# Last feed-forward of a two-layer decoder: another order of blocks and final products, output in three parts

### What is the reference?

```python
def _layernorm(x, axis=-1, eps=1e-05):
    m = jnp.mean(x, axis=axis, keepdims=True)
    v = jnp.var(x, axis=axis, keepdims=True)
    return (x - m) / jnp.sqrt(v + eps)

def _L1_ffn_ref(x, gate_w, Wg, Wu, Wd):       # 8 experts, K = 128: every token of a batch row
    logits = jnp.einsum('bsd,de->bse', x, gate_w)
    affinity = jax.nn.softmax(logits, axis=-1)
    affinity_T = jnp.transpose(affinity, (0, 2, 1))
    gating, index = jax.lax.top_k(affinity_T, K)
    x_sel = x[b_idx, index]
    g = jnp.einsum('bekd,edi->beki', x_sel, Wg)
    u = jnp.einsum('bekd,edi->beki', x_sel, Wu)
    h = jax.nn.silu(g) * u
    out = jnp.einsum('beki,eid->bekd', h, Wd)
    contrib = out * gating[..., None]
    return jnp.zeros_like(x).at[b_idx, index].add(contrib)

...
x = _layernorm(x + _L1_xattn_ref(...), axis=-1)
x = _layernorm(x + _L1_ffn_ref(x, ...), axis=-1)
return x
```

### What was edited?

The first four blocks run in the order (0, 0), (1, 0), (0, 1), (1, 1). The first of the added ones, (1, 0), is issued between the transposition of xT's second half and the wait for its copy. The softmax of the experts' weights moves from behind the second block to behind the third. The last down products run in the order of `LAST_SUMS`: expert 6 half 0, expert 7 half 0, expert 6 half 1, expert 7 rows 4 and 5, expert 7 rows 6 and 7 (these into bank 0). Norm and output go in three parts of 4, 2 and 2 rows; ACT norms the first part as R times rstd plus a shift that POOL computes, DVE the other two.

```diff
--- before.py
+++ after.py
@@ -191,6 +191,11 @@
             + ["down3T", "up3T", "gate3T", "x2T.0"] + [f"hid.{t}.0" for t in range(4)] + ["x2T.1"] + [f"hid.{t}.1" for t in range(4)]
             + ["W5T", "k5.0", "xnT.0", "xnT.1", "router.0", "router.1", "srow.0", "srow.1", "v5.1", "xp.0"]
             + ["x4T.0", "q5.0", "q5.1", "x5T.0"])
+MOE_BLOCKS = [(0, 0), (1, 0), (0, 1), (1, 1)] + [(e, c) for e in range(2, E1) for c in range(2)]
+LAST_SUMS = [(E1 - 2, 0, HB), (E1 - 1, 0, HB), (E1 - 2, HB, B), (E1 - 1, HB, HB + 2), (E1 - 1, HB + 2, B)]
+SUM_BANKS = {part: 4 + (2 * part[0] + part[1] // HB) % 4 for part in itertools.product(range(E1), (0, HB))}
+SUM_BANKS[E1 - 1, HB + 2] = 0
+OUT_PARTS = [(0, HB), (HB, HB + 2), (HB + 2, B)]
 DVE_JOBS = (list(DVE_FIRST) + ["q2.0"]
             + ["logits8", "cexp", "cT", "up.0", "up.1", "up.2", "up.3", "v5.0", "k5.1", "scol"]
             + ["rank", "cumU", "xp.1", "xp.2", "dposA.0", "dposS.0", "dposA.1", "dl.0", "dposS.1", "dl.1", "x4T.1", "x5T.1", "logits6"])
@@ -435,7 +440,7 @@
     g8 = sb("g8", [8, 8]); m8 = sb("m8", [8, 1]); c8 = sb("c8", [8, 8]); t64 = sb("t64", [8, 8, 8]); e64 = sb("e64", [8, 8, 8])
     r8 = sb("r8", [8, 8]); c8w = sb("c8w", [8, G, 32]); euler = sb("euler", [8, 8]); cT = sb("cT", [128, 8]); cexp = sb("cexp", [128, 4, B])
 
-    aff = sb("aff", [128, B, E1]); am = sb("am", [128, B])
+    aff = sb("aff", [128, B, E1]); am = sb("am", [128, B]); out_shift = sb("out_shift", [128, HB]); out_shift_at = []
     hidE = [big[:, i * NI * B * T:(i + 1) * NI * B * T].rearrange("p (i n) -> p i n", i=NI) for i in range(2)]
     Wg6 = V2full[:, 0:E1 * IW].rearrange("p (e n) -> p e n", e=E1)
     Wu6 = V2full[:, E1 * IW:2 * E1 * IW].rearrange("p (e n) -> p e n", e=E1)
@@ -479,12 +484,11 @@
         sp.dma_start(Wg6, a["L1_ffn_Wg"].rearrange("e d n -> d e n")).then_inc(experts_loaded, 16)
         sp.dma_start(Wu6, a["L1_ffn_Wu"].rearrange("e d n -> d e n")).then_inc(experts_loaded, 16)
         sp.dma_start(Wd6, a["L1_ffn_Wd"].rearrange("e (i p) d -> p (e i) d", p=128)).then_inc(experts_loaded, 16)
-        for c in range(2):
-            sp.wait_ge(event("out_ready"), c + 1)
-            sp.dma_start(out.rearrange("b t d -> t b d")[:, c * HB:(c + 1) * HB, :],
-                         X[0][:, c * HB:(c + 1) * HB, :]).then_inc(stored, 16)
-
-        sp.wait_ge(stored, 32)
+        for n, (lo, hi) in enumerate(OUT_PARTS):
+            sp.wait_ge(event("last_out_ready" if n else "first_out_ready"), max(n, 1))
+            sp.dma_start(out.rearrange("b t d -> t b d")[:, lo:hi, :], X[0][:, lo:hi, :]).then_inc(stored, 16)
+
+        sp.wait_ge(stored, 16 * len(OUT_PARTS))
 
 
     @block.gpsimd
@@ -652,7 +656,14 @@
                 .then_inc(event("hC_ready"), 1)
         rstds()
         attention_pool(at5)
-        rstds()
+        normed = powers.n
+        for n, (lo, hi) in enumerate(OUT_PARTS):
+            pool.wait_ge(ln_var, normed + n + 1)
+            powers.then(P_.tensor_tensor(out=rstd[:, lo:hi], in0=ve[:, lo:hi], in1=neg_half[:, 0:hi - lo], op=ALU.pow))
+            if lo == 0:
+                step(P_.tensor_scalar(out=out_shift[:], in0=mv[:, lo:hi, 0], scalar1=-1.0, scalar2=None, op0=ALU.mult))
+                pool.wait_ge(ln_rstd, powers.n)
+                out_shift_at.append(powers.then(P_.tensor_tensor(out=out_shift[:], in0=out_shift[:], in1=rstd[:, lo:hi], op=ALU.mult)))
 
 
     @block.scalar
@@ -925,13 +936,17 @@
 
 
         for k in range(E1 * NI * 2):
-            if k == NI * 2:
+            if k == NI * 3:
                 dring.wait_copied(act, "logits6")
                 A_(aff[:], aff[:], ACT.Exp).then_inc(event("aff_exp"), 1)
             act.wait_ge(event("gate_ready"), k + 1)
             if k >= 4:
                 act.wait_ge(event("hidden_ready"), k - 3)
             A_(silu6[k % 4], PS[:, k % 2, :], ACT.Silu).then_inc(event("silu_ready"), 1)
+        act.wait_ge(ln_rstd, out_shift_at[0])
+        for b in range(HB):
+            ins = A_(X[0][:, b, :], R[:, b, :], ACT.Identity, scale=rstd[:, b:b + 1], bias=out_shift[:, b:b + 1])
+        ins.then_inc(event("first_out_ready"), 1)
 
 
     @block.vector
@@ -953,15 +968,18 @@
 
         var_sent = Count(ln_var)
 
-        def norm_stats(src, c):
-
-            for b in range(c * HB, (c + 1) * HB):
+        def norm_stats_of(src, lo, hi):
+
+            for b in range(lo, hi):
                 ins = V_.bn_stats(st[:, b, :], src[:, b, :])
             step(ins)
-            for b in range(c * HB, (c + 1) * HB):
+            for b in range(lo, hi):
                 ins = V_.bn_aggr(mv[:, b, :], st[:, b, :])
             step(ins)
-            var_sent.then(V_.tensor_scalar(ve[:, c * HB:(c + 1) * HB], mv[:, c * HB:(c + 1) * HB, 1], EPS, None, ALU.add))
+            var_sent.then(V_.tensor_scalar(ve[:, lo:hi], mv[:, lo:hi, 1], EPS, None, ALU.add))
+
+        def norm_stats(src, c):
+            norm_stats_of(src, c * HB, (c + 1) * HB)
 
         def norm_apply(src, dst, done, c):
 
@@ -1466,45 +1484,67 @@
 
         V_.tensor_copy(half(xT, 1), bank4(take("x5T.1"))).then_inc(dring.copied, 1)
         dve.wait_ge(at5.x_ready, B)
-        for e in range(E1 + 1):
-            if e < E1:
-                for k in range(NI * 2):
-                    n = e * NI * 2 + k
-                    c, i = k // NI, k % NI
-                    dve.wait_ge(event("up_ready"), n + 1)
-                    dve.wait_ge(event("silu_ready"), n + 1)
-                    if e >= 2:
-
-                        dve.wait_ge(event("down_ready"), 2 * (e - 1))
-                    V_.tensor_tensor(hidE[e % 2][:, i, c * 512:(c + 1) * 512], silu6[n % 4], PS[:, 2 + n % 2, :],
-                                     ALU.mult).then_inc(event("hidden_ready"), 1)
-            if e == 0:
-                i = take("logits6")
-                lg = PS[:, i, 0:B * E1].rearrange("p (b e) -> p b e", b=B)
-                step(V_.tensor_reduce(am[:], lg, axis=AX.X, op=ALU.max))
-                V_.tensor_tensor(aff[:], lg, wide(am[:], [128, B, E1]), ALU.subtract).then_inc(dring.copied, 1)
-                dve.wait_ge(dring.copied, dring.emptied)
-                dve.wait_ge(event("aff_exp"), 1)
-                step(V_.tensor_reduce(am[:], aff[:], axis=AX.X, op=ALU.add))
-                step(V_.reciprocal(am[:], am[:]))
-                step(V_.tensor_tensor(aff[:], aff[:], wide(am[:], [128, B, E1]), ALU.mult))
-            if e >= 1:
-                p = e - 1
-                for c in range(2):
-                    dve.wait_ge(event("down_ready"), 2 * p + c + 1)
-                    for b4 in range(HB):
-                        b = c * HB + b4
-                        if p >= 1:
-
-                            dve.wait_ge(event("summed"), B * (p - 1) + b + 1)
-                        V_.scalar_tensor_tensor(R[:, b, :], PS[:, 4 + (2 * p + c) % 4, b4 * D:(b4 + 1) * D],
-                                                aff[:, b, p:p + 1], (R if p else X[1])[:, b, :],
-                                                ALU.mult, ALU.add).then_inc(event("summed"), 1)
-                    if p == E1 - 1:
-                        dve.wait_ge(event("summed"), B * p + HB * (c + 1))
-                        norm_stats(R, c)
-        for c in range(2):
-            norm_apply(R, X[0], "out_ready", c)
+        summed_as = {}
+
+        def hidden6(m):
+            e, c = MOE_BLOCKS[m]
+            for i in range(NI):
+                n = m * NI + i
+                dve.wait_ge(event("up_ready"), n + 1)
+                dve.wait_ge(event("silu_ready"), n + 1)
+                if e >= 2:
+
+                    dve.wait_ge(event("down_ready"), 2 * (e - 1))
+                V_.tensor_tensor(hidE[e % 2][:, i, c * 512:(c + 1) * 512], silu6[n % 4], PS[:, 2 + n % 2, :],
+                                 ALU.mult).then_inc(event("hidden_ready"), 1)
+
+        def expert_weights():
+            i = take("logits6")
+            lg = PS[:, i, 0:B * E1].rearrange("p (b e) -> p b e", b=B)
+            step(V_.tensor_reduce(am[:], lg, axis=AX.X, op=ALU.max))
+            V_.tensor_tensor(aff[:], lg, wide(am[:], [128, B, E1]), ALU.subtract).then_inc(dring.copied, 1)
+            dve.wait_ge(dring.copied, dring.emptied)
+            dve.wait_ge(event("aff_exp"), 1)
+            step(V_.tensor_reduce(am[:], aff[:], axis=AX.X, op=ALU.add))
+            step(V_.reciprocal(am[:], am[:]))
+            step(V_.tensor_tensor(aff[:], aff[:], wide(am[:], [128, B, E1]), ALU.mult))
+
+        def expert_sum(p, lo, hi, downs):
+
+            dve.wait_ge(event("down_ready"), downs)
+            for b in range(lo, hi):
+                if p >= 1:
+
+                    dve.wait_ge(event("summed"), summed_as[p - 1, b])
+                summed_as[p, b] = len(summed_as) + 1
+                V_.scalar_tensor_tensor(R[:, b, :], PS[:, SUM_BANKS[p, lo], (b - lo) * D:(b - lo + 1) * D],
+                                        aff[:, b, p:p + 1], (R if p else X[1])[:, b, :],
```

(77 more changed lines are left out.)

### What does the profiler show before the change?

How to read it: one execution, slowest core, us unless ns; L and a number is a source line. 1 busy time by engine, 2 the same in 40 slices (tenths; PEclk the granted TensorE clock), 3 DMA queues, 4 the chain that set the end, 5 groups by cost and what they waited for, 6 DMA issues and landing times.

```text
span 388.1 us, 9573 instructions
## 1 busy us (share of the span) xinstructions
PE 354.7 (91%) x3793; PEld 237.8 (61%) x3793; DVE 277.1 (71%) x711; ACT 210.6 (54%) x427; POOL 145.3 (37%) x127
## 2 busy tenths in 40 slices
PE   4988888799989899989999998999998999999991
PEld 2655666467748465657777767466764566666671
DVE  6898787769758978887999977755765445454446
ACT  2855568775762629899999930144454521222210
POOL 5948972483451600077899951100111000000002
PEclk9999999999999999999999999999999999999997
DMA  6436100000000030412233420810000000000001
GB/s 171 90 73 32 10 3 1 4 2 3 3 2 0 3 18 2 128 41 90 82 117 104 106 12 3 279 49 3 2 5 2 0 0 0 2 1 0 2 0 54
DMA packets 36520, 14.52 MB, mean 37 GB/s; under 512 B 26164, under 2 KB 33773, under 8 KB 36477
## 3 DMA queue, kind: packets, MB, share of 16 engines
q1 hardware_dynamic: 35178, 13.21, 14.7%
q10 hardware_dynamic: 1299, 0.71, 0.6%
HBM read 12.63 MB, written 0.57 MB: 34 GB/s over the span
## 4 chain that ended last, share of the span: by engine, by line
PE 77%; DVE 12%; ACT 5%; issue 3%; POOL 1%; DMA 1%; POOLq 0%; DVEq 0%
PE PS L2058 10%; PE PS L2157 7%; PE PS L2161 7%; PE PS L2188 7%; PE PS L1634 6%; PE PS L1607 5%; PE PS L2045 5%; PE PS L1583 5%; DVE mxp L1069 4%; PE PS L1540 4%; PE PS L1850 2%; PE PS L1535 2%; PE PS L1546 2%; PE PS L1602 2%; PE PS L1645 2%
## 5 line engine op out<-in xcount | busy, mean ns | idle before, releaser
L695 ACT ACTIVATE att<-PS 103x384 f32<-103x384 f32 (+1 forms) x96 | 43.9, 527 | 33.2 <-PE PS L1613 33.2
L1069 DVE TENSOR_REDUCE mxp<-PS 128x4 f32<-128x308 f32 (+1 forms) x96 | 47.6, 539 | 19.8 <-PE PS L1583 19.6
L934 ACT ACTIVATE kM<-PS 128x512 f32<-128x512 f32 x32 | 19.1, 597 | 55.4 <-PE PS L2157 55.4
L538 POOL TENSOR_TENSOR rstd<-ve,neg_half 128x4 f32<-128x4 f32 x6 | 6.2, 1026 | 104.3 <-DVE ve L964 104.3
L1479 DVE TENSOR_TENSOR big<-kM,PS 128x512 f32<-128x512 f32 x32 | 21.9, 688 | 27.3 <-PE PS L2161 26.0
L1395 DVE TENSOR_TENSOR_SCAN big<-big,PS 128x768 f32<-128x768 f32 x22 | 38.2, 1746 | 2.5 <-PE PS L2045 2.2
L544 POOL TENSOR_TENSOR rstd<-ve,neg_half 128x1 f32<-128x1 f32 x24 | 14.3, 594 | 67.8 <-DVE ve L1005 67.8
L2157 PE MATMUL PS<-xT,V 128*128 128x512 f32 x64 | 33.0, 596 | 1.2 <-DVE xT L1467 0.8
L2161 PE MATMUL PS<-xT,V 128*128 128x512 f32 x64 | 32.7, 592 | 0.0
L2188 PEld LDWEIGHTS PS<-big 128*128 128x128 f32 x256 | 29.7, 192 | 3.3 <-issue 3.3
L2188 PE MATMUL PS<-big 128*128 128x128 f32 x256 | 29.7, 275 | 0.0
(11 more groups left out here) (361 smaller groups left out, 812.4 us busy)
## 6 DMA issues: line engine op xcount, KB each, us to landing
kM<-Cdram SPq DMA_DIRECT2D x6, 384.0 KB, 3.5
XH<-Cdram SPq DMA_DIRECT2D x5, 384.0 KB, 3.5
xT<-Cdram SPq DMA_DIRECT2D x5, 384.0 KB, 3.9
V<-in_L_ffn_Wg SPq DMA_DIRECT2D x1, 1024.0 KB, 5.9
V<-in_L_ffn_Wu SPq DMA_DIRECT2D x1, 1024.0 KB, 8.5
out_x<-X SPq DMA_DIRECT2D x2, 256.0 KB, 2.3
ctxN<-in_ctx ACTq DMA_DIRECT2D x1, 308.0 KB
X<-in_x SPq DMA_DIRECT2D x1, 256.0 KB, 3.6
```

Source lines behind the costliest of these rows:

```text
L695: A_((PTk if at.packed else PT)[0:at.kt, i % 2, g], bank4(at.bank("exp", i, g), at.kt)[:, 0:nt, :], ACT.Exp, scale=at.scale).then_inc(at.e ...
L1069: V_.tensor_reduce(mxp[:, b % 3, g, 0:J], PS[:, at.bank("max", b, g), 0:J * nk].rearrange("p (j k) -> p j k", j=J), axis=AX.X, op=ALU.max) ...
```

### How fast was the old version?

| | before |
|---|---|
| time, median of 3 runs | 391.08 us (389.5 to 392.7) |
| the profiled execution's own time | 389.95 us |
| its span | 388.1 us |
| busy: PE, DVE, ACT, POOL | 91%, 71%, 54%, 37% |
| granted TensorE clock | 0.995 |
| chain that ended last, by engine | PE 77%, DVE 12%, ACT 5%, issue 3%, POOL 1%, DMA 1% |
| chain, share of L2157, L2161, L2188 | 7% each |
| stores of the output | 2 of 256 KB each, 2.3 us from issue to landing |

### Faster or slower?

About level: a run takes 0.42% less time than it did.

| | before | after |
|---|---|---|
| time, median of 22 runs each | 390.85 us (389.31 to 392.75) | 389.2 us (387.8 to 390.94) |
| ratio of the times | | 0.9958 (95% interval 0.9943 to 0.9972) |
| the profiled execution's own time, its span | 389.95, 388.1 us | 390.94, 389.1 us |
| start of the stage's first gate product | 292.63 | 295.48 |
| from there to the end of the span | 95.47 | 93.62 |

A forecast was written before the change was run, and what follows sets the result against it. TensorE was taken to set the pace, with only the turn and the tail uncovered. 0.4 (turn) + 0.4 (statistics) + 0.3 (power) + 0.6 (rows) + 0.2 (store) = 1.9 us of 391.08, so 389.2 us, range 387.4 to 391.0.

The forecast's parts named there:

- two places that TensorE's work doesn't cover: Last feed-forward: TensorE sets the pace almost without a gap, except the turn into the stage and the tail behind its last product.
- The turn: Turn into the stage: one gate product of block (1, 0) partly fills TensorE's 0.78 us wait for VectorE's copy; 0.4 us gained.
- The move of the exponential: At the turn: the exponential moves past two more blocks and costs nothing, as TensorE has buffered work there.
- The first half's statistics under TensorE: Tail: the first half's norm statistics (1.50 us) run under TensorE's work; VectorE ends near 382.7 instead of 383.12, 0.4 us gained.
- The last power: Tail: the last power covers 2 columns instead of 4, about 0.75 us instead of 1.04; 0.3 us gained.
- The last rows: Tail: two rows of output instead of four remain behind the last power; 0.6 us gained.
- The last store: End of the tail: the last store is 128 KB instead of 256 KB; 0.2 us taken off its 2.3 us.
- The way to the other side: GpSimd's new steps take 1.5 us or more each, both later powers start over a microsecond late, stores bunch: kernel 392.3 us.
- ScalarE's four rows run beside this: Tail: ScalarE norms four rows alongside the other steps; no size given in the sum.

### Why was the prediction right, and where its terms were not?

The forecast was 389.2 us, 1.9 us less; the medians of 22 runs each say 390.85 and 389.2, a ratio of 0.9958 (0.9943 to 0.9972), and the traces 1.85 us from the start of the stage to the end. That the time was met to a tenth is partly luck: the forecast took 1.9 us off a first median of 391.08 us, and both were about 0.25 us too large. The main cause is what stands behind the last matrix product: the tail went from 8.44 to 6.86 us, 1.58 of the 1.85. The turn into the stage gave the other 0.26. The tail read 6.86, 6.89 and 6.86 us in three executions whose tail is that of the kernel after; that of the kernel before was read once.

**What bounds the stage.** The prediction put all the gain in two places that TensorE's work doesn't cover, the turn and the tail. That held: from the transposes of the second half to the last down product only the turn's 0.26 us changed, and with the old order of the first blocks put back alone those 0.26 us returned and the tail stayed (6.89).

**The turn: taken as 0.4 us, measured 0.26.** The mechanism was right: a gate product fills TensorE's wait of 0.78 us in part, and the up product then waits for VectorE's first hidden product, which is queued behind the copy. The remaining wait was 0.52 us. The prediction didn't work its 0.4 out. Against the transposes, that up product does start 0.37 us earlier (1.98 us behind them instead of 2.35), but the gate product after it only 0.26 (2.94 instead of 3.20): it stands 0.96 us behind a product that waited, and 0.85 behind one that didn't. With the hidden product put ahead of the copy alone, TensorE waited for nothing, the stretch became another 0.78 us shorter and the kernel took 388.14 us (0.9940 of before, 0.9923 to 0.9956; 4 runs). So the whole gap was worth 1.04 us, and the change took a quarter of it. The move of the exponential was free, as said, though it is one block and not two: TensorE's rows from 302 to 314 us list no wait.

**The first half's statistics under TensorE: taken as 0.4 us, measured 0.26.** They start 2.37 us ahead of TensorE's end instead of 0.59, as forecast (377.3 against 379.66). The miss is one of addition: from 378.8 the prediction's own steps, 1.13, 0.57, 0.9, 0.57 and 0.9 us, end at 382.87 and not near 382.7, which is 0.25 us ahead of 383.12. So little is left because VectorE now pays the small steps three times: a set of statistics takes 0.98 us on two rows (the prediction had 0.9) and 1.49 on four. With the old order of the down products put back alone the tail was 7.83 us, 0.97 longer, and the kernel took 389.83 us. The Trainium skill, "VectorE: DVE Perf Modes", section "The TRN2 errata", says that a VectorE operation that reads the on-chip buffer pays a fixed extra latency per instruction, once for a large tile and each time for small ones. The trace agrees in kind for the step that adds eps to the variances: it took 0.17 us on two columns as on four.

**The last power: 0.3 us, measured 0.32** (1.04 to 0.72 us; the prediction read between a row of one column, which it gave as 0.58 us where the row has a mean of 594 ns, and one of four).

**The last rows: 0.6 us, measured 0.51** (from the power's end to the last row 1.15 us before, 0.64 after).

**The last store: 0.2 us, measured 0.49.** This is the term that was sized most wrongly, 0.29 us too small and without a working; by luck it made up for most of what the turn (0.14), the statistics (0.14) and the rows (0.09) fell short. The landing went from 2.3 us for 256 KB to 1.8 for 128 KB, and the way from the last row to the end of the span from 2.71 to 2.22. The Trainium skill, "DMA: Bandwidth & Descriptors", section "Anatomy of one DMA", fits a DMA of GpSimd's path as about 2.0 us and the bytes over 436 GB/s, by which, as an estimate, half the size saves 0.3 us and 128 KB takes 2.3. These stores go through SyncE and landed in 1.8 us; here the measurement decides.

**The way to the other side** was that GpSimd's negation and multiplication for the first part take 1.5 us or more each. They took 0.23 and 0.20 us, and the next power started 0.08 us behind its statistics.

**What the prediction did not see** is that two of its parts depend on each other. It said "ScalarE's four rows run beside this" and gave them no price. With VectorE norming the first four rows alone, the tail was 7.86 us, 1.00 longer, and the kernel took 390.06 us, no longer clear of before. With the second half in one part alone, it was 7.68 us (389.52 us for the kernel). With both put back, so that of the tail's changes the order alone was left, it was 7.74 (389.0 us). The medians of these kernels don't resolve such shares, the tails of the traces do. So the order is worth 0.70 us by itself; the split without ScalarE costs 0.12 and ScalarE without the split brings 0.06, both hardly more than the reading's 0.05, but both together bring 0.88 (and 0.61 with the old order). The reason is the wait for the last power: in one part it is 1.16 us, and VectorE's four rows (1.1 us) fit into it; in two parts only 0.80 us, filled by two rows, and four rows more run past the power and hold up the last two.

### What carries over to other kernels?

Behind the last matrix product, put the reductions of a finished part under the products of another, then shrink the part that ends last; each step there (statistics, power, rows, store) gave back less than its half here. Splitting paid here only when the work that used to fill the waits went to an idle engine, so price two such changes together and not one by one. When a block is moved into an engine's wait, read what its second instruction waits for: here a bank that was freed by an instruction queued behind the very copy that the move was to bypass.

### What did the hardware show that was not expected?

TensorE's clock fell to its lower level (0.50 of full speed, 1.2 of 2.4 GHz) for some 3 us in some executions of code that was the same in all: near 160 us in four of the eight profiled executions. In the profiled execution after, by stretch (us, busy PE with its instructions, PEld, DVE, ACT, POOL, granted clock, DMA share, GB/s):

```profile
158.00:160.00 2.00, 2.00 (x27) 1.36 (x29) 1.09 (x2) 1.46 (x2) 0.00 (x0) 1.00 0.23 35
160.00:162.00 2.00, 2.00 (x32) 1.62 (x21) 1.03 (x4) 1.97 (x4) 0.00 (x0) 0.50 0.90 184
162.00:164.00 2.00, 2.00 (x34) 1.83 (x40) 1.17 (x2) 0.74 (x2) 0.00 (x0) 0.64 0.95 379
```

From 150 to 160 us the trace has TensorE busy all the time, and still the clock fell. The execution before kept 1.00 there. With the turn put back, the profiled execution had its drop elsewhere, at 0.50 from 293 to 295 us. Executions without a drop up to the stage reached its first gate product at 292.63 (before), 292.15 and 292.09 us; with the drop near 160 us it was 293.45 to 295.48, so more than the drop varies there. What sets it off stays open. It is as large as the change, and is why one profiled execution's span can't judge 1.65 us.

At the turn a wait cost more than its listed idle time: TensorE's 0.52 us cost 0.78, and the 0.78 us of before cost 1.04. The products on both sides of the wait stood further apart than the 0.86 us of an unbroken row.

The two stores of 128 KB landed in 1.8 us each when the three issues spread over 2.63 us (three executions), and in 2.2 us when they fell within 1.47 or 1.60 us (one each). No run changed the spacing alone, and two stores of 256 KB landed in 2.3 us whether issued within 1.63 or 2.97 us. So that stores issued close together land later is suggested for the small ones, not shown.
